# Attention and expert feed-forward layer on eight cores: keys by contraction halves, another order in batch one, dense head features and spread expert weights

**Trace summary.** How to read it: one execution, slowest core, us unless ns; L and a number is a source line. 1 busy time by engine, 2 the same in 40 slices (tenths; PEclk the granted TensorE clock), 3 DMA queues, 4 the chain that set the end, 5 groups by cost and what they waited for, 6 DMA issues and landing times.

```text
span 152.5 us, 4161 instructions; the slowest of 8 cores (150.1 to 152.5 us)
## 1 busy us (share of the span) xinstructions
PE 139.1 (91%) x1724; PEld 94.1 (62%) x1724; DVE 85.5 (56%) x284; ACT 81.7 (54%) x137; POOL 10.4 (7%) x23
## 2 busy tenths in 40 slices
PE   5799959998999999999999899999999998969980
PEld 5686636765776775876865557665544545647750
DVE  1464960398551695297982057477338789856010
ACT  3005854875873967783758648384543838640000
POOL 7103000000000040000210000011000011000000
PEclk9999996999999999999999999999999999999999
DMA  5799999999999989989989600009999999800000
GB/s 56 180 289 347 333 322 282 307 333 310 314 320 312 287 258 236 310 302 308 314 219 284 239 8 2 4 0 293 278 284 326 316 313 348 332 3 0 4 4 26
DMA packets 7294, 34.32 MB, mean 225 GB/s; under 512 B 846, under 2 KB 3062, under 8 KB 5606
## 3 DMA queue, kind: packets, MB, share of 16 engines
q1 hardware_dynamic: 6982, 33.71, 72.0%
q10 hardware_dynamic: 288, 0.28, 0.7%
HBM read 33.93 MB, written 0.06 MB: 223 GB/s over the span
## 4 chain that ended last, share of the span: by engine, by line
PE 74%; DVE 11%; DMA 4%; ACT 4%; issue 3%; POOL 1%; ACTq 0%; DVEq 0%
PE PS L878 13%; PE PS L889 13%; PE PS L969 11%; PE PS L906 8%; PE PS L1160 7%; PE PS L923 7%; DMA wqT<-in_wq 4%; PE PS L932 4%; PE PS L1015 1%; PE PS L981 1%; PE PS L976 1%; PE PS L954 1%; DVE stats L604 1%; POOL rstd L309 1%; PE PS L1063 1%
## 5 line engine op out<-in xcount | busy, mean ns | idle before, releaser
L410 ACT ACTIVATE p_sb<-PS,sc_bias,sc_scale 125x896 f32<-125x896 f32 (+1 forms) x24 | 26.3, 1095 | 18.6 <-PE PS L906 18.6
L645 DVE TENSOR_SCALAR p_sb<-p_sb 125x896 f32<-125x896 f32 (+1 forms) x24 | 15.0, 625 | 30.2 <-ACT p_sb L410 30.1
L889 PE MATMUL PS<-wv_raw,ctx_tail 128*125 128x256 f32 (+1 forms) x96 | 25.1, 396 | 1.3 <-DVE ctx_tail L639 1.3
L878 PE MATMUL PS<-ctx_tail,wk_raw 128*128 128x376 f32 x64 | 24.6, 512 | 0.5 <-ACT room_v L400 0.5
L969 PE MATMUL PS<-w_slots,ownT 128*64 128x384 f32 x112 | 20.5, 496 | 0.8 <-ACT room_q L448 0.5
L889 PEld LDWEIGHTS PS<-wv_raw,ctx_tail 128*125 128x125 f32 (+1 forms) x96 | 16.8, 187 | 5.1 <-issue 1.5
L906 PE MATMUL PS<-q_bd,room_k 32*125 32x112 f32 (+1 forms) x384 | 16.9, 290 | 0.9 <-ACT room_k L391 0.7
L923 PEld LDWEIGHTS PS<-p_sb,room_v 125*32 125x32 f32 (+1 forms) x768 | 11.0, 110 | 9.9 <-issue 8.9
L385 ACT ACTIVATE room_h<-room_h 128x1124 f32<-128x1124 f32 x15 | 17.1, 1139 | 0.0
L878 PEld LDWEIGHTS PS<-ctx_tail,wk_raw 128*128 128x128 f32 x64 | 11.9, 198 | 6.3 <-ACT room_v L400 0.9
L923 PE MATMUL PS<-p_sb,room_v 125*32 125x56 f32 (+1 forms) x768 | 14.8, 216 | 0.4 <-issue 0.2
(11 more groups left out here) (147 smaller groups left out, 144.0 us busy)
## 6 DMA issues: line engine op xcount, KB each, us to landing
w_slots<-in_wgu SPq DMA_DIRECT2D x7, 1536.0 KB, 13.4
room_h<-in_ctx SPq DMA_DIRECT2D x8, 1124.0 KB, 9.7
w_slots<-in_wd SPq DMA_DIRECT2D x4, 1536.0 KB, 17.2
ctx_tail<-in_ctx SPq DMA_DIRECT2D x8, 376.0 KB, 8.2
room_h<-in_wgu SPq DMA_DIRECT2D x1, 1536.0 KB, 9.2
pack<-in_pack SPq DMA_DIRECT2D x1, 1424.5 KB, 18.2
x_sb<-in_x SPq DMA_DIRECT2D x1, 336.0 KB, 8.0
wqT<-in_wq ACTq DMA_DIRECT2D x1, 256.0 KB, 6.5
```

The lines of the kernel that those rows point to most:

```text
L410: nc.scalar.activation(p_sb[0:r, n % 2].rearrange("p (g x) -> p g x", g=NG4), PS[0:r, S_BANK:S_BANK + GR, 0:KH * PAIR], ACT.Exp, bias=sc_b ...
L645: nc.vector.tensor_scalar(p, p, EXP_MIN, EXP_MAX, ALU.max, ALU.min).then_inc(s.p_ready, 1)
L878: ins = mm(PS[:, K_BANK[j], 0:TAIL], wk_raw[:, k, js], ctx_tail[:, w % TAILS, k, 0:TAIL], start=(k == 0), stop=(k == KH - 1))
L889: ins = mm(PS[0:rows[c], K_BANK[half], c % 2 * H:(c % 2 + 1) * H], ctx_tail[:, w % TAILS, k, keys], wv_raw[:, k], start=(k == 0), stop=(k ...
```

**Starting point.**

- time, median of 3 runs: 153.63 us (153.28 to 155.17)
- profiled execution: 154.25 us
- its span, slowest core: 152.5 us
- spans of the 8 cores: 150.1 to 152.5 us
- PE busy: 139.1 us (91%), 1724 instructions
- PEld busy: 94.1 us (62%)
- DVE busy: 85.5 us (56%)
- ACT busy: 81.7 us (54%)
- POOL busy: 10.4 us (7%)
- DMA: 34.32 MB, mean 225 GB/s

**Task.**

```python
def attention(hs, at, mask):                 # hs: layernorm(x), 8 x 56 x 256; at: 8 x 1500 x 256
    q = clean(proj(hs, Wq, bq)); k = clean(proj(at, Wk, bk)); v = clean(proj(at, Wv, bv))   # 16 heads of 16
    scores = clip(q @ k.T / 4, -50, 50)      # masked keys become -10000, then clip(-50, 50)
    probs = softmax(scores); probs = probs / (probs.sum(-1) + 1e-8)
    delta = clean((probs @ v).merge_heads() @ Wo.T + bo)
    delta = clip(residual_scale, 0, 0.3) * delta
    return (delta - mean) / sqrt(var + 1e-5) * ln_gamma + ln_beta

def feed_forward(x):                         # 64 experts, top 6 (grouped), capacity 48, width 96
    w, ids = grouped_topk(sigmoid(x @ gate_w), bias)
    y = routed experts: silu(x @ w_gate) * (x @ w_up) @ w_down, summed with w, only the first 48 tokens of an expert
    return y + silu(x @ ws_gate) * (x @ ws_up) @ ws_down

x = x + attention(layernorm(x), ctx, mask)
x = x + feed_forward(layernorm(x))
```

**Patch.**

- First keys: the key weights and the first window arrive in two DMAs each, split by the contraction, and the four key products run with the contraction's half outside. Two of six filler products ahead of them go. The first queries' product is written to another bank.
- Batch one: the head sums of window 0 come earlier on VectorE and ScalarE, the normalisation of the other tokens later; the weighed values of chunk 1 stand ahead of the next keys, and the transposes of the other tokens one place later. One head sum of window 1 moves from ScalarE to VectorE.
- Clean-up: four operations for five.
- Dense features: odd heads' values are stored behind their ones, even heads' ahead of them. After the division, a predicated copy merges even and odd heads, so that features fill two tiles of 128 partitions, and the output projection (and the same product for the value bias) has two contraction steps for four.
- Expert weights: the capacity test and the product are one operation for each half of the experts, written to partitions 0 and 64; TensorE spreads a column over 32 rows by using it as broadcast weights against the identity, 32 products into four banks in place of 8 transposes of copied weights. The shared expert's down projection moves ahead of the last position product, and four filler products go.

```diff
 HIDDEN_ORDER = {0: 1, 1: 1, 2: 1, 5: 2, 6: 3, 3: 4, 4: 4, 7: 5}
-WT_BANKS = (6, 7)
+WT_BANKS = (6, 7, 1, 3)
 DOWN_BANK = 5
-EARLY_IN = 2 * KH + 2 + 1 + NG4 + B * CH
-PACK = 3 * H + E + 1 + KH * E + 2 * KH * F + H + NT * S + NG4 * H
+EARLY_IN = 2 * KH + 2 + 1 + KH + B * CH
+PACK = 3 * H + E + 1 + KH * E + 2 * KH * F + H + NT * S + KH * H
...
             if w >= 0:
-                eng.wait_ge(s.summed, KH * (w + 1) - 1)
-            if w == 0:
-                eng.wait_ge(s.first_sum, 1)
+                eng.wait_ge(s.summed, KH * (w + 1) - min(w + 1, HEADS))
+            if 0 <= w < HEADS:
+                eng.wait_ge(s.first_sum, w + 1)
...
             sp.dma_start(x_sb[:, 0], x_in[:, 0]).then_inc(x_own_in, 16)
-            sp.dma_start(wk_raw[:], wk_in).then_inc(wk_in_, 16)
-            load_tail(0)
+            sp.dma_start(wk_raw[:, 0], wk_in[:, 0]).then_inc(wk_half_in, 16)
+            sp.dma_start(ctx_tail[:, 0, 0, 0:TAIL], ctx_in[0, :, 0, HEAD:T]).then_inc(tail_half_in, 16)
+            sp.dma_start(wk_raw[:, 1], wk_in[:, 1]).then_inc(wk_in_, 16)
+            sp.dma_start(ctx_tail[:, 0, 1, 0:TAIL], ctx_in[0, :, 1, HEAD:T]).then_inc(s.tail_in[0], 16)
...
                         if w + 1 < windows:
-                            if not general and w > 0:
-                                sum_head(w + 1, 0)
+                            if not general:
+                                sum_head(w if w == 0 else w + 1, 0)
                             keys_saved(w + 1, 0)
-                            if not general and w == 0:
-                                sum_head(0, 0)
...
                             tokens_turned(tile)
-                        if not general and w == 0:
-                            turned(2, slice(TT, TOK), 0)
...
                             keys_saved(w + 1, 1)
+                        if not general and w == 0:
+                            turned(2, slice(TT, TOK), 0)
...
                         if not general and w == 0:
-                            turned(3, slice(TT, TOK), 1)
...
                     if c == 2:
+                        if not general and w == 0:
+                            turned(3, slice(TT, TOK), 1)
...
                             values_saved(w + 1, 0)
-                        if not general and w == 0:
-                            sum_head(1, 1)
...
                     hidden_turned(j)
-                act.wait_ge(s.weights_ready, 1)
-                for i in range(2):
-                    jobs = slice(i * JOBS // 2, (i + 1) * JOBS // 2)
-                    experts = slice(E // 2 + i * E // 4, E // 2 + (i + 1) * E // 4)
-                    nc.scalar.copy(w_rep[OWN:OWN + S, jobs].rearrange("p g e f -> p (g e) f"),
-                                   wtok[:, experts].unsqueeze(2).to_broadcast([S, E // 4, FS])).then_inc(s.rep_high, 1)
...
                 def clean(dst, src, a, m, ready):
+                    step(nc.vector.tensor_scalar(a, src, -LIMIT, LIMIT, ALU.max, ALU.min))
                     nc.vector.tensor_scalar(m, src, 0.0, 0.0, ALU.mult, ALU.is_equal)
-                    nc.vector.tensor_scalar(a, src, 0.0, LIMIT, ALU.max, ALU.min)
-                    step(nc.vector.tensor_scalar(dst, src, 0.0, -LIMIT, ALU.min, ALU.max))
-                    step(nc.vector.tensor_tensor(dst, dst, a, ALU.add))
+                    step(nc.vector.scalar_tensor_tensor(out=dst, in0=src, scalar=0.0, in1=a, op0=ALU.min, op1=ALU.max))
...
                     dve.wait_ge(s.pv_done, CH * per * (b + 1))
-                    o = PS[:, O_BANK, 0:NG4 * S]
-                    step(nc.vector.transpose(den_T[:].rearrange("p b x -> p (b x)"), o))
-                    step(nc.vector.reciprocal(rden_T[:], den_T[:, :, HD]))
-                    step(nc.vector.transpose(rden[:].rearrange("p (b x) -> p b x", x=32),
-                                             rden_T[:].unsqueeze(2).to_broadcast([128, NG4 * S // 32, 32])))
-                    nc.vector.tensor_tensor(ctxT[:, :, b % 4 * S:(b % 4 + 1) * S], o.rearrange("p (g s) -> p g s", g=NG4),
-                                            rden[:].rearrange("p (g s) -> p g s", g=NG4), ALU.mult).then_inc(s.ctx_ready, 1)
+                    cols = slice(b % 4 * S, (b % 4 + 1) * S)
+
+                    def weighed(par):
+                        return PS[:, O_BANK, par * OW:par * OW + KH * S].rearrange("p (k s) -> p k s", k=KH)
+
+                    def factor(par):
+                        return rden[:, par, 0:KH * S].rearrange("p (k s) -> p k s", k=KH)
+
+                    step(nc.vector.transpose(den_T[:], PS[:, O_BANK, 0:2 * OW]))
+                    sums = den_T[:, HD:2 * OW - HD].rearrange("p (o x) -> p o x", o=2)[:, :, 0:OW - HD:32]
+                    step(nc.vector.reciprocal(rden_T[:].rearrange("p (o x) -> p o x", o=2), sums))
+                    step(nc.vector.transpose(rden[:].rearrange("p o (b x) -> p (o b) x", x=32),
+                                             rden_T[:].unsqueeze(2).to_broadcast([128, 2 * OW // 32, 32])))
+                    nc.vector.tensor_tensor(ctx_odd[:], weighed(1), factor(1), ALU.mult)
+                    step(nc.vector.tensor_tensor(ctxT[:, :, cols], weighed(0), factor(0), ALU.mult))
+                    nc.vector.copy_predicated(ctxT[:, :, cols], odd_rows.to_broadcast([128, KH, S]), ctx_odd[:]).then_inc(s.ctx_ready, 1)
...
                     first = t == 0
-                    if not general and w == 0 and c == 0:
-                        sum_head(0, 1)
+                    if not general and w == 0 and c == 2:
+                        sum_head(1, 1)
...
                 if not general:
-                    step(normalised([xn[:, i] for i in range(1, NT)], [x_sb[:, i] for i in range(1, NT)], 1, 2))
-                    clean_normalised(1, NT)
+                    sum_head(0, 1)
...
                             clip(n + 1)
+                        if not general and n == 0:
+                            step(normalised([xn[:, i] for i in range(1, NT)], [x_sb[:, i] for i in range(1, NT)], 1, 2))
+                            clean_normalised(1, NT)
...
                 dve.wait_ge(s.pos_psum, 1)
-                step(nc.vector.tensor_scalar(room_left[:], PS[0:S, M_BANK, 0:E], CAP - 0.5, None, ALU.is_lt))
-                nc.vector.tensor_tensor(wtok[:], wtok[:], room_left[:], ALU.mult).then_inc(s.weights_ready, 1)
-                dve.wait_ge(s.weights_ready, 1)
-                for i in range(2):
-                    jobs = slice(i * JOBS // 2, (i + 1) * JOBS // 2)
-                    nc.vector.tensor_copy(w_rep[0:S, jobs].rearrange("p g e f -> p (g e) f"),
-                                          wtok[:, i * E // 4:(i + 1) * E // 4].unsqueeze(2).to_broadcast([S, E // 4, FS])
-                                          ).then_inc(s.rep_low, 1)
+                for half in range(2):
+                    experts = slice(half * E // 2, (half + 1) * E // 2)
+                    nc.vector.scalar_tensor_tensor(out=w_halves[half * OWN:half * OWN + S], in0=PS[0:S, M_BANK, experts], scalar=CAP - 0.5,
+                                                   in1=wtok[:, experts], op0=ALU.is_lt, op1=ALU.mult).then_inc(s.weights_ready, 1)
                 for i in range(JOBS // 2):
-                    dve.wait_ge(s.wT_psum, i // 2 + 1)
+                    dve.wait_ge(s.wT_psum, i + 1)
                     dve.wait_ge(s.hT_saved, max(TURN_ORDER.index(2 * i), TURN_ORDER.index(2 * i + 1)) + 1)
-                    at = i % 2 * 256
...
                         hT[:, 2 * i:2 * i + 2], hT[:, 2 * i:2 * i + 2],
-                        PS[:, WT_BANKS[i // 2], at:at + 256].rearrange("p (g t) -> p g t", g=2).unsqueeze(2).to_broadcast([128, 2, SUB, 128]),
+                        PS[:, WT_BANKS[i], 0:256].rearrange("p (g t) -> p g t", g=2).unsqueeze(2).to_broadcast([128, 2, SUB, 128]),
...
                             head = i // 2 * 8 + 2 * g + i % 2
-                            ins = mm(PS[32 * g:32 * g + VW, O_BANK, i * S:(i + 1) * S], v_sb[0:r, w % 2, c, head],
+                            at = i % 2 * OW + i // 2 * S
+                            ins = mm(PS[32 * g:32 * g + VW, O_BANK, at:at + S], v_sb[0:r, w % 2, c, head],
...
                     bank_next(s.od_saved, t + 1)
-                    for g in range(NG4):
-                        ins = mm(PS[0:TT, M_BANK, 0:H], ctxT[:, g, t % 2 * TT:(t % 2 + 1) * TT], wo4[:, g], start=(g == 0), stop=(g == NG4 - 1))
+                    for k in range(KH):
+                        ins = mm(PS[0:TT, M_BANK, 0:H], ctxT[:, k, t % 2 * TT:(t % 2 + 1) * TT], wo[:, k], start=(k == 0), stop=(k == KH - 1))
...
                     stay_awake(2, S_BANK)
-                    pe.wait_ge(xT_ready, 1)
+                    bank_next(q_saved, 1)
...
                         for k in range(KH):
-                            ins = mm(PS[:, O_BANK, j * TT:(j + 1) * TT], wqT[:, k, j * 128:(j + 1) * 128], xT[:, k, 0:TT],
```

(119 more changed lines are left out.)

**Predicted.** TensorE was taken to bound the kernel through the windows. Savings of 3.9 + 0.5 + 2.5 + 0.8 = 7.7 us, less 1 us for late context, took 153.6 to 146.9 us, range 144.8 to 149.8.

**Effect.** Change in run time: -3.8%.

The changed kernel takes 147.60 us (median of 4 runs, 147.48 to 147.97) for 153.51 us before; the ratio is 0.9624, with a 95% interval of 0.9597 to 0.965, so about 5.9 us less. The profiled execution took 147.7 us at a span of 145.1 us, with all cores between 144.6 and 145.1 us; before it was 154.25 us at 152.5 us, with cores from 150.1 to 152.5 us.

A forecast was written before the change was run, and what follows sets the result against it.

The forecast's parts named there:

- the last tile: Output projection's last tile: projection and one clean-up operation leave the chain to the routing, the merge adds; 0.5 us net saved.
- the microsecond taken back: Windows 2 and 3: their context may come late, as DMA engines are 0.96 busy and TensorE is ahead; 1 us lost.
- Batch one: 2.5 us with the fillers: Batch one: values about 1.5 us earlier, slow stretch gone or shorter, transposes now cost; with two fillers less, 2.5 us saved.
- Dense features: 3.9 us forecast in the full stretch: Windows: six projection products fewer save 2.9 us, two of the bias product 1.0; together 3.9 us.
- the VectorE work that the change adds there should be free: Windows, 60 to 80 us: VectorE is busy about 14 of 20 us, so its added work should cost no time.
- Hand-over of the expert weights: 0.8 us forecast: Last pick to down projection, 4.2 us: operations and copies shrink, shared product and 32 small products add; 0.8 us saved.

**Why the prediction was right, and where its steps missed.**

It forecast 146.9 us, 6.7 us less, from 144.8 to 149.8 us; 147.6 us were measured, 5.9 us less. The main cause of the gain is batch one's order: with the old order put back alone the kernel took 150.8 us, 3.2 us more. Of these, 1.4 us are TensorE's standing on every core and about 1.9 a low clock on the slowest one. The dense head features come second (149.93 us with the old layout alone, 2.3 us more). The new hand-over of the expert weights (148.38 us with the old one, 0.8 us more) and the first keys (147.85 us with six fillers and one DMA for each transfer, 0.25 us more) come last; their times are not clear of the noise, and their worth is read from the traces (1.16 and 0.4 us). The four parts add up to 6.6 us for 5.9 measured; the time outside the span, below, moved with two of them.

That the total came so near is luck in part. For batch one and the first keys 2.5 us were forecast and 3.45 measured; for the dense features, with the last tile and the microsecond taken back, 3.4 forecast and 2.3 measured. The two errors nearly cancel.

Below, a window is one batch's keys, a tile 112 tokens, and "the path" runs from mark to mark through the least of the eight cores in each stretch.

- **Batch one: 2.5 us with the fillers, right in kind.** TensorE stood 1.31 us for a head sum and 0.46 us for an eviction. The new order takes 1.88 us out and gives 0.49 us back one chunk later, since the transposes that had filled a wait now stand on TensorE's path; the first scores come 0.41 us earlier. That is 1.8 us on every core. The rest is the clock: before, five of eight cores of the profiled execution were granted half clock, the lower of the two levels (1.2 for 2.4 GHz), for one stretch that began at or right behind these waits, and it cost them 1.4 to 1.6 us; the other three had the same waits and kept their clock. The time is the slowest core's, so a mean granted clock of 0.990 or less in 14 of 80 core executions was met in 8 of 10 runs, and these took 153.3 us for 152.1 of the two others. Where in these executions the low stretch lay, no trace says. After the change, with the waits gone, none of 32 core executions was that low. The Trainium skill ("TensorE: Matmul & The Clock Gate", Part 1, What's actually happening) says that the activity monitor of the clock gate sets one of two states, by how busy TensorE has been lately; the traces agree on the two, with 1.0 and 0.5 the only levels in them. But filler products in the two waits of the old kernel, with which no core lost its clock in the profiled execution, brought nothing that can be measured (153.0 for 153.17 us, ratio 1.0 with an interval of 0.9957 to 1.0043): the standing stayed on every core, and only useful work drawn into it takes it out.
- **Dense features: 3.9 us forecast in the full stretch, 2.2 us measured.** The removed matmuls were sized a little high: a projection fell from 1.9 to 1.03 us, so 0.87 us for each pair of products and not 0.96; four of them in the windows would be 3.5 us. The step that failed was "the VectorE work that the change adds there should be free". The division of a window's weighed values by their softmax sums grew from 1.51 to 1.96 us on VectorE, as one multiply of 224 columns (0.39 us) became two of 112 (0.27 each), a predicated copy (0.29) and wider transposes. TensorE waits for it at the weighed values of window 3 (0.25 us more than before) and ahead of tile 1's projection (0.35 us), and the shared experts' product now waits for the bank that VectorE reads late (0.54 us). With the merge left out, and so the odd heads' features, TensorE's path ended 1.2 us earlier, but of the 0.54 us only 0.15 went: the rest comes from TensorE being earlier and not from the added work. The Trainium skill ("VectorE: DVE Perf Modes", The TRN2 errata) says that VectorE operations with a source in SBUF are slower than specified by a fixed cost for each instruction, and not by a factor. These multiplies read PSUM and SBUF, and the trace agrees in kind, as half the columns saved only 0.12 of 0.39 us.
- **One microsecond back for context that comes late: the amount came, the cause did not.** ScalarE stood once for a head of the context, 0.60 us on one of eight cores, and TensorE did not stand for it there; 1.2 us were given back at VectorE, as above (0.25, 0.35, 0.54 and 0.1 at tile 0). That the microsecond was right is luck.
- **Last tile: 0.5 us forecast, 0.2 us measured.** From the start of the last weighed values to the bias sum behind the projection pass 4.38 us before and after, though the projection itself shrank by 0.87 us and the division grew by 0.46. VectorE, in order, first multiplies the early hidden values (1.36 us), and these start when ScalarE has loaded its table (1.28 us) and applied the function (1.16 us). Only the clean-up's operation, 0.19 us, was gained.
- **Hand-over of the expert weights: 0.8 us forecast, 1.16 us in the trace.** From the last pick to the down projection 4.20 us became 3.04. The last position product starts 0.39 us after the pick, for 0.82 before: the four fillers that went took 1.06 us, the shared product that came ahead of it takes 0.48. From its start to the first multiply pass 1.48 us for 2.28, as two operations on VectorE (0.40 us) stand for two that waited on each other and the copies behind them, and the multiply needs only the first eight of the 32 small products.
- **Outside the span.** The time exceeds the slowest core's span by 1.8 us before and by 2.5 us after, so some 0.8 us of what the spans gained (slowest span 151.4 to 145.05 us) never reached the time. The prediction had no term for it. The kernels with the old order or the old hand-over of weights had 1.8 us, all with both new ones 2.4 to 2.7 us in the median, whatever else they held. No trace shows what happens there; this stays open.

**What to carry to other kernels.**

Look first at the waits of the engine that bounds the stretch, and move work that is needed anyway into them: here that brought 3.2 us with the low clock that went with the waits, and 1.4 us without it, for 2.3 us from all removed projection matmuls less the waits that they uncovered. Where a bounding engine is shortened, ask again which engine feeds it: a chain on VectorE that was just hidden (here 1.5 us of division) shows at once when it grows by 0.45 us. And with eight cores, a stretch at half clock on one of them is paid by the whole program, so compare the cores' clocks and not only the slowest one's page.

**What the runs showed of the hardware.**

- TensorE fell to half clock at or right behind short waits in a row (1.31 and 0.46 us) on five of eight cores in one profiled execution, on one of eight in another with the same waits, and not on the others, with the same work. In 14 of 80 core executions of the kernel before the mean clock was 0.990 or less. With the old hand-over of the weights it also fell on one of eight cores, near the down projection, after TensorE had been busy 2.70 of 4.0 us.
- TensorE stops in the middle of a row of small products, 0.3 to 1.0 us, for nothing that the profile shows, at places that differ from core to core, in some profiled executions and not in others; in the case shown the DMA share was 1.05. What causes it was not tried.
- 32 products with weights of 32 columns into four column groups, each over 128 columns, took 1.95 us; eight transposes of 128 columns took 1.15 us. So the gain of the new form is not TensorE's: it came from VectorE and ScalarE, whose copies it makes needless, and from the fillers that went with them.
